# GpSimd's affine rows tile by tile, and another hand-written order of the stages, in a four-layer graph network kernel

## The chip, the cores and the metric

The kernel runs on one core of one Trainium2 chip. The metric is the device time of one execution in microseconds (us): the median of three runs, 3895.77 us before the change. Five engines matter: TensorE (PE; the loads of its weights are listed as PEld), VectorE (DVE), ScalarE (ACT), GpSimd (POOL), and SyncE (SP), which issues most DMAs.

## The reference

Sixteen graphs of N = 512 nodes with D = 256 features pass through four graph attention layers. Each layer's result is added to its input and normalised over the features.

```python
x = _layernorm(x + _L0_gnn_ref(x, adj, ...))   # scores s1_i + s2_j, leaky relu 0.1, masked softmax, attn @ hidden, elu
x = _layernorm(x + _L1_gnn_ref(x, adj, ...))   # three blocks: attention over x, then a 256 -> 1024 -> 256 gelu network
x = _layernorm(x + _L2_gnn_ref(x, adj, ...))   # as L0 with slope 0.2, and only the 16 largest weights of a row kept
x = _layernorm(x + _L3_gnn_ref(x, adj, ...))   # 8 heads of 32: q k^T masked softmax @ v, relu, @ Wo
# one block l of L1:
agg = einsum("bij,bjd->bid", softmax(mask(leaky(si[:, :, None] + sj[:, None, :] + attn_b[l]))), x)
h = layernorm(x + agg, g1[l], beta1[l])
x = layernorm(h + gelu(h @ W1[l] + b1[l]) @ W2[l] + b2[l], g2[l], beta2[l])
```

All is float32, and a layer norm of L1 has a gain and a shift for each feature ("affine").

## The kernel before

All weights stay in SBUF. A graph is one batch: its 512 nodes are four row tiles of 128, tiles 0 and 1 are half 0 and tiles 2 and 3 are half 1. Two slots, A and B, each have a full set of buffers, two PSUM banks `work` and two banks `acc`. The batches alternate between the slots, and the second part of one batch is interleaved with the first part of the next, so that one batch's dependences are covered by the other's work.

The interleaving is written out by hand in the list `HALF`. An entry names a part, a layer and stages: "middle" is the batch that goes through L0, L1.0, L1.1 and the start of L1.2; "ending" is the older batch in the other slot, in the rest of L1.2, in the norm L1, in L2 and L3; "starting" is the next batch of the older slot. One pass of the list is called a half here. A run has an opening pass, a loop of 7 iterations with two halves each (`to_a`, `to_b`), and a closing pass. Every engine walks the same list and executes the stages in which it has a part, in that order, with semaphores between the engines. So an entry's place decides the order on every engine separately: moving a stage past stages in which an engine has no part changes nothing on that engine.

Stages that matter below, with the engines that have a part in them:
- `hT0`, `hT1`: PE transposes the normed rows (L1067), ACT copies feature chunk 0 (L972) and DVE chunk 1 (L775) to SBUF. `xT0`, `xT1` do the same for a layer's input (ACT L911 or L908, DVE L630 or L627).
- `f100` to `f103`, `f110` to `f113`: a quarter of the first network's columns for half 0 and half 1. PE multiplies (L1174), ACT applies gelu out of the two `work` banks (L982). `f200` to `f213`: PE's second product (L1188).
- `bc`: PE spreads the source scores (L1126). `zs0`, `zs1`: ACT adds the target scores, two tiles each (L928). `mx0`, `mx1`: DVE masks two tiles with the row minimum or maximum (L651; L648 in L2), then does the leaky relu (L658) and the small L663. `exp0`, `exp1`: ACT (L942). `pT0` to `pT3`: PE transposes the weights (L1138), ACT (L950) copies even tiles and DVE (L711) odd ones. `agg0`, `agg1`: PE (L1152), and in L0 and L2 also ACT (L961, L963).
- `sum0`, `xsum0` and so on: DVE sums (L745, L754, L757, L784) and takes statistics, then GpSimd takes the reciprocal root (`rsqrt`, L503). `norm0`, `xnorm0`: DVE normalises (L732). `ha0`, `ha1` (into `R`) and `xa0`, `xa1` (into `X`): GpSimd multiplies by the gain and adds the shift (`affine`, L510 and L513), as soon as the norm is there. After `xa1` of L1.0 it also adds a shift to `X1` (L547).
- `sq0` to `sq7`, `sr0` to `sr7`: PE computes the scores of four heads in a stage `sq` (L1223); DVE masks two in `sq` and two in `sr` (L826). `ex`, `uT`, `pc`, `pv`: exponentials (ACT L1000), transposes (PE L1235, copied by ACT L1011 and DVE L837), outputs (PE L1254, ACT L1021). `load` starts the DMAs of the next batch (SP and GpSimd).

Of the kernel before, what the change touches and what calls it, by code (L numbers as in the profile page):

```python
# [9 lines left out]
ALU = mybir.AluOpType  # L10
# [47 lines left out]
def build(nc, x, adj, w0, a01, a02, attn_w, attn_b, w1, b1, w2, b2, g1, beta1, g2, beta2,  # L58
# [98 lines left out]
    with ExitStack() as ctx:  # L157
# [205 lines left out]
        def half_rows(half):  # L363
            return slice(half * HT, (half + 1) * HT)
# [107 lines left out]
        def _(pool):  # L472
# [32 lines left out]

            def affine(s, it, key, half, dst, gain, shift):
                l = L1K.index(key[:4])
                at = half_rows(half)
                pool.wait_ge(normed.sems[s], normed.value(it, key, half))
                pool.tensor_tensor(dst[:, at, :], HX[s][:, at, :], gain[:, l:l + 1, :].broadcast_to([P, HT, D]), ALU.mult)\  # L510
                    .then_inc(affine_half.sems[s], 1)
# [815 lines left out]
```

## Time and profile before

| | before |
|---|---|
| median of three runs | 3895.77 us (3891.89 to 3896.2) |
| time of the profiled execution | 3898.82 us |
| its span, first to last instruction | 3896.9 us |
| PE, DVE, ACT, POOL busy | 3453.9, 2408.7, 2204.8, 695.6 us |
| mean granted clock of TensorE | 0.946 of full |

The span is nearly the whole time, and the profiled execution is 3 us above the median. A busy share is an average over all stages; it does not say which engine is waited for in one of them.

### The profile page before, as it was taken

The page shows a single profiled execution, that of the slowest core. Times are in us where ns is not written, and L with a number is a line of the kernel's source. Part 1 is how long each engine was busy: PE and PEld are TensorE (multiplying, and loading weights), DVE is VectorE, ACT ScalarE, POOL GpSimd, SP SyncE. Part 2 cuts the span into 40 slices and gives each one's busy share as a digit, 9 for nine tenths or more (in the row PEclk, how much of TensorE's full clock was granted, in tenths as well). Part 3 has the DMA queues.
Part 4 walks back from the last instruction along what each step waited for, and adds up shares of the span by engine and source line. Part 5 has one row for each costly group of instructions (what it writes and reads, how often), then busy time and mean ns, then how long its engine had stood idle before and what let it go on. Part 6 is the DMA issues. An engine that isn't in the chain of part 4 may idle for free.

```text
span 3896.9 us, 60670 instructions
## 1 busy us (share of the span) xinstructions
PE 3453.9 (89%) x18816; PEld 2690.3 (69%) x18816; DVE 2408.7 (62%) x6661; ACT 2204.8 (57%) x4383; POOL 695.6 (18%) x684
## 2 busy tenths in 40 slices
PE   6789989898998989989898898989989899898976
PEld 5667767767777677777777677677767777677653
DVE  3366676666657566676666756566666666766554
ACT  2256556565564746556575564746646565565633
POOL 1211121121212111121121211112121121211110
PEclk8799999999999999999999999999999999999988
DMA  5000000000000000000000000000000000000000
GB/s 129 0 1 12 7 12 7 6 6 6 12 7 6 6 6 12 7 12 6 1 12 7 12 7 6 7 7 12 6 12 7 1 12 6 12 7 1 1 6 6
DMA packets 42354, 39.73 MB, mean 10 GB/s; under 512 B 10017, under 2 KB 40993, under 8 KB 42017
## 3 DMA queue, kind: packets, MB, share of 16 engines
q1 hardware_dynamic: 33568, 27.17, 2.4%
q0 software_dynamic: 8448, 8.39, 1.5%
q8 instruction: 172, 2.82, 0.3%
q14 instruction: 166, 1.35, 0.1%
HBM read 35.55 MB, written 8.39 MB: 11 GB/s over the span
## 4 chain that ended last, share of the span: by engine, by line
PE 48%; issue 33%; DVE 8%; ACT 5%; POOL 5%; DVEq 0%; DMA 0%; POOLq 0%; ACTq 0%; SPq 0%
PE acc L1188 7%; PE work L1174 7%; PE acc L1152 6%; PE work L1097 4%; PE acc L1223 4%; PE acc L1254 3%; POOL rstd L503 3%; PE acc L1235 3%; PE work L1203 2%; PE acc L1283 2%; PE work L1067 2%; PE work L1110 2%; ACT PT L1000 2%; PE work L1235 2%; PE work L1138 1%
## 5 line engine op out<-in xcount | busy, mean ns | idle before, releaser
L1174 PE MATMUL work<-XT,w_sb 128*128 128x256 f32 x3072 | 740.6, 389 | 79.6 <-ACT XT L972 60.9
L503 POOL TENSOR_TENSOR rstd<-var_eps,minus_half 128x2 f32<-128x2 f32 x320 | 233.5, 730 | 3027.9 <-DVE var_eps L727 3027.9
L1188 PE MATMUL acc<-w_sb,gT 128*128 128x256 f32 x3072 | 741.3, 389 | 0.0
L1174 PEld LDWEIGHTS work<-XT,w_sb 128*128 128x128 f32 x3072 | 565.6, 192 | 215.5 <-issue 60.1
L1188 PEld LDWEIGHTS acc<-w_sb,gT 128*128 128x128 f32 x3072 | 588.4, 196 | 101.2 <-issue 22.8
L982 ACT ACTIVATE gT<-work,b_sb 128x256 f32<-128x256 f32 x768 | 346.4, 473 | 227.0 <-PE work L1174 222.5
L1152 PE MATMUL acc<-X,PT 128*128 128x256 f32 x1536 | 359.8, 388 | 32.0 <-ACT PT L950 31.3
L1152 PEld LDWEIGHTS acc<-X,PT 128*128 128x128 f32 x1536 | 292.1, 194 | 86.9 <-issue 48.5
L711 DVE COPY PT<-work 128x512 f32<-128x512 f32 x160 | 110.2, 688 | 237.4 <-PE work L1138 234.7
L718 DVE BATCH_NORM_STATS2 stats<-R 128x6 f32<-128x256 f32 x640 | 240.9, 418 | 11.0
L1152 PE MATMUL acc<-V,PT 128*128 128x256 f32 x1024 | 234.7, 382 | 4.0 <-ACT PT L950 3.8
L982 ACT ACT_TABLE_LOAD x183 | 234.8, 1283 | 3.2
L920 ACT ACTIVATE V<-work 128x258 f32<-128x258 f32 (+1 forms) x192 | 74.1, 386 | 282.5 <-PE work L1097 282.5
L651 DVE CUSTOM_DVE_ANT_0 T<-T,pos 128x512 f32<-128x512 f32 x256 | 178.8, 735 | 63.1 <-ACT T L928 63.1
L658 DVE SCALAR_TENSOR_TENSOR T<-T 128x512 f32<-128x512 f32 x320 | 217.2, 684 | 0.0
L1152 PEld LDWEIGHTS acc<-V,PT 128*128 128x128 f32 x1024 | 192.8, 191 | 31.6 <-issue 4.6
L942 ACT ACTIVATE T<-T,neg_max 128x512 f32<-128x512 f32 x256 | 182.2, 713 | 55.2 <-DVE neg_max L663 51.4
L950 ACT ACTIVATE PT<-work 128x512 f32<-128x512 f32 x160 | 94.7, 592 | 207.7 <-PE work L1138 207.7
L1138 PE MATMUL work<-ident,T 128*128 128x128 f32 x1280 | 176.8, 278 | 31.2 <-ACT T L942 18.4
L928 ACT ACTIVATE T<-work,s 128x512 f32<-128x512 f32 x192 | 117.9, 688 | 144.5 <-PE work L1126 144.5
L1138 PEld LDWEIGHTS work<-ident,T 128*128 128x128 f32 x1280 | 152.7, 143 | 62.5 <-ACT T L942 25.0
L1000 ACT ACTIVATE PT<-PT,head_min 128x512 f32<-128x512 f32 x256 | 182.7, 715 | 0.5
(146 smaller groups left out, 6015.0 us busy)
## 6 DMA issues: line engine op xcount, KB each, us to landing
HX<-in_x SPq DMA_DIRECT2D x16, 512.0 KB, 3.9
pos<-in_adj POOLq DMA_DIRECT2D x16, 512.0 KB, 5.5
out<-X SPq DMA_DIRECT2D x32, 256.0 KB, 2.1
w_sb<-in_L_gnn_W SPq DMA_DIRECT2D x6, 1024.0 KB, 7.9
g_sb<-in_L_gnn_g SPq DMA_DIRECT2D x6, 128.0 KB, 4.7
c_sb<-in_L_gnn_beta SPq DMA_DIRECT2D x3, 128.0 KB, 4.3
PT<-in_L_gnn_b SPq DMA_DIRECT2D x3, 128.0 KB, 5.5
beta_sb<-in_L_gnn_beta SPq DMA_DIRECT2D x1, 384.0 KB, 7.7
```

Of the source, the lines that this page charges most:

```text
L503: pool.tensor_tensor(rstd[s][:, half_rows(half)], var_eps[s][:, half_rows(half)], minus_half[:], ALU.pow)\
L651: dve.tensor_tensor_reduce(T[s][:, t, :], T[s][:, t, :], pos[s][:, t, :], 1.0, HIGHEST, ALU.add, ALU.min, neg_row[s][:, t:t + 1]).then_inc ...
L658: dve.scalar_tensor_tensor(T[s][:, t, :], T[s][:, t, :], ALPHA[key], T[s][:, t, :], ALU.mult, ALU.max if key == "L2" else ALU.min).then_in ...
L718: last = dve.bn_stats(stats[s][:, t, :], R[s][:, t, :])
L942: act.activation(to, T[s][:, t, :], ACT.Exp, bias=neg_max[s][:, t:t + 1], scale=1.0 if key == "L2" else -1.0, accum_out=den[s][:, t:t + 1] ...
L982: act.activation(gT[s][:, f, :], u.bank[:, 0:HN], ACT.Gelu, bias=b1_sb[:, l, f:f + 1]).then_inc(u.evacuated, 1)
L1000: act.activation(z, z, ACT.Exp, bias=head_min[s][:, n:n + 1], scale=-1.0, accum_out=den3[s][:, m, half * HT + i, r:r + 1]).then_inc(exp_do ...
L1138: last = pe.transpose(u.bank[:, j * P:(j + 1) * P], T[s][:, t, j * P:(j + 1) * P], ident[:])
L1152: last = pe.matmul(acc[s][half][:, t % HT, :], PT[s][:, j, t * P:(t + 1) * P], src[s][:, j, 0:D], start=(j == 0 and t % HT == 0), stop=(j ...
L1174: last = pe.matmul(u.bank[:, 0:HN], w1_sb[:, l, c, f * P:(f + 1) * P], XT[s][:, c, half * HN:(half + 1) * HN], start=(c == 0), stop=(c == ...
L1188: last = pe.matmul(acc[s][half][:, i, :], gT[s][:, f, i * P:(i + 1) * P], w2_sb[:, l, f, :], start=(f == 0 and i == 0), stop=(f == FC - 1) ...
L1235: last = pe.transpose(use.bank[:, j * P:(j + 1) * P], score_tile(s, n)[:, j * P:(j + 1) * P], ident[:])
```

## The change

`affine` did each of its two steps for the two tiles of a half in one GpSimd instruction of 512 elements for each partition, with the gain or shift row broadcast; now each step is two instructions of 256, and the last of them signals. The shift of `X1` was one instruction of 1024 and is now four of 256. What is computed is the same. `HALF` holds the same stages in another order. The changed core:

```diff
-                pool.tensor_tensor(dst[:, at, :], HX[s][:, at, :], gain[:, l:l + 1, :].broadcast_to([P, HT, D]), ALU.mult)\
-                    .then_inc(affine_half.sems[s], 1)
+                for t in tiles(half):
+                    last = pool.tensor_tensor(dst[:, t, :], HX[s][:, t, :], gain[:, l, :], ALU.mult)
+                last.then_inc(affine_half.sems[s], 1)
                 pool.wait_ge(affine_half.sems[s], affine_half.value(it, key, half))
-                pool.tensor_tensor(dst[:, at, :], dst[:, at, :], shift[:, l:l + 1, :].broadcast_to([P, HT, D]), ALU.add)\
-                    .then_inc(affine_done.sems[s], 1)
+                for t in tiles(half):
+                    last = pool.tensor_tensor(dst[:, t, :], dst[:, t, :], shift[:, l, :], ALU.add)
+                last.then_inc(affine_done.sems[s], 1)
...
-                        pool.tensor_tensor(X1[s][:], X1[s][:], beta2_sb[:, L - 1:L, :].broadcast_to([P, NT, D]), ALU.add)\
-                            .then_inc(x1_shifted.sems[s], 1)
+                        for t in range(NT):
+                            last = pool.tensor_tensor(X1[s][:, t, :], X1[s][:, t, :], beta2_sb[:, L - 1, :], ALU.add)
+                        last.then_inc(x1_shifted.sems[s], 1)
```

The list, read engine by engine, changes at these places (m is "middle", e is "ending"; the rest of each engine's order stays):

| place | engine | order before | order after |
|---|---|---|---|
| 1 | PE | m L0 bc; e L1.2 f100 f101 hT1 f102 f103 f200 f110; m pT0; e f201 f111; m pT1 agg0 pT2 pT3; e f202 | e f100 f101; m bc; e hT1 f102 f103 f200; m pT0; e f110; m pT1 agg0; e f201 f111; m pT2; e f202; m pT3 |
| 1 | ACT | e f100; m zs0; e f101 hT1; m zs1; e f102 f103; m exp0 exp1; e f110; m pT0; e f111; m agg0 | e f100 f101 hT1; m zs0 zs1; e f102 f103; m exp0 exp1 pT0; e f110; m agg0; e f111 |
| 2 | ACT | e L2 exp0; m L1.0 hT0 ... f103; e exp1; m f110 f111 | m hT0; e exp0 ...; m f103 f110 f111; e exp1 |
| 2 | DVE | e L1 norm1; m L1.0 pT3 | m pT3; e norm1 |
| 3 | DVE | m L1.0 xnorm0; e L2 norm0; e L3 xT0; e L2 sum1; m L1.1 xT0; e L2 norm1 | e norm0; m xnorm0; e L3 xT0; e sum1; e norm1; m L1.1 xT0 |
| 3 | PE | e L3 xT0; m L1.1 xT0; m L1.0 f212; e L3 v0 | e xT0 v0; m xT0; m f212 |
| 3 | POOL | m L1.0 xa1; e L3 load | e load; m xa1 |
| 4 | PE | e uT2 uT3; m L1.1 pT2 pT3; e sq2 uT4 uT5; m agg1; e uT6; m hT0; e uT7; m f100; e sq3; m f101; e pv0; m hT1; e uT8; m f102 f103 | e uT2; m pT2; e uT3 sq2; m pT3; e uT4 uT5; m agg1; e uT6 uT7; m hT0; e sq3; m f100 f101 hT1; e pv0; m f102 f103; e uT8 |
| 4 | DVE | m pT3; e sq2; m sum0; e sr2; m norm0; e uT5; m hT0; e uT7; m sum1 norm1; e sq3 | e sq2; m pT3 sum0; e sr2; m norm0; e uT5 uT7; m hT0 sum1; e sq3; m norm1 |
| 4 | ACT | e ex6; m pT2; and m hT0; e ex10; m f100; e ex11; m f101 | m pT2; e ex6; and e ex10; m hT0; e ex11; m f100 f101 |
| 5 | PE | m L1.1 f212 f213; e sq7 pv2; later m L1.2 xT1; e uT28 | m f212; e sq7; m f213; e pv2; later e uT28; m xT1 |

A few more exchanges of neighbours go with these: on PE sq4 with m f201, on ACT v0 of L3 with m xT0, uT8 with f102 f103, and ex22 with f113.

## Rows read from the trace of the kernel before

**Rows 1.** The page, part 1: busy us, share of the span and instructions of each engine.
```profile
PE 3453.9 (89%) x18816; PEld 2690.3 (69%) x18816; DVE 2408.7 (62%) x6661; ACT 2204.8 (57%) x4383; POOL 695.6 (18%) x684
```

**Rows 2.** Windows (busy us of each engine, granted clock): one half; then two stretches in it.
```profile
core 0: us, PE busy (x) PEld busy (x) DVE busy (x) ACT busy (x) POOL busy (x), PEclk, DMA share, GB/s
1845.40:2081.10 235.70, 215.29 (x1177) 167.76 (x1175) 150.50 (x416) 139.15 (x275) 43.40 (x42) 0.95 0.03 8
...
1919.20:1926.00 6.80, 5.61 (x13) 4.55 (x14) 2.74 (x10) 3.30 (x7) 3.23 (x3) 0.50 0.01 2
1926.00:1932.80 6.80, 6.43 (x31) 5.11 (x30) 4.66 (x14) 3.85 (x8) 0.00 (x0) 1.00 0.01 2
```

**Rows 3.** Groups by line and shape: count, busy us, mean ns, idle before and its releasers.
```profile
L510 POOL TENSOR_TENSOR R<-HX,g_sb 128x512 f32<-128x512 f32 x96 | 121.9, 1270 | 91.8 <-DVE HX L732 89.3 <-DVE wg_sb L575 2.5
...
L547 POOL TENSOR_TENSOR X<-X,beta_sb 128x1024 f32<-128x1024 f32 x16 | 37.6, 2349 | 0.0
...
L982 ACT ACT_TABLE_LOAD x183 | 234.8, 1283 | 3.2
```

**Rows 4.** Single lines: shortest, median and longest duration in ns.
```profile
L648 DVE CUSTOM_DVE_ANT_0 T<-T,pos x64: 680/690/1748, 272.8 to 3778.2; 128x512 f32<-128x512 f32 x64
...
L651 DVE CUSTOM_DVE_ANT_0 T<-T,pos x256: 676/687/1537, 24.7 to 3707.1; 128x512 f32<-128x512 f32 x128
...
L732 DVE TENSOR_SCALAR X<-R,mean_var,rstd x256: 403/411/1426, 42.3 to 3893.8; 128x256 f32<-128x256 f32 x128
...
L658 DVE SCALAR_TENSOR_TENSOR T<-T x320: 672/685/694, 25.9 to 3779.6; 128x512 f32<-128x512 f32 x160
```

**Rows 5.** Timeline of place 1: start us, us, engine, line; idle before in brackets.
```profile
1850.98 1.26 ACT L928 ACTIVATE T<-work,V 128x512 f32<-128x512 f32 x2
...
1855.10 0.47 ACT L982 ACTIVATE gT<-work,b_sb 128x256 f32<-128x256 f32 x1 [0.18 <-PE work L1174]
...
1859.44 0.72 ACT L942 ACTIVATE T<-T,neg_max 128x512 f32<-128x512 f32 x1
...
1852.74 0.71 PE L1067 MATMUL work<-ident,HX 128*128 128x128 f32 x4 [0.45 <-ACT gT L982]
...
1864.21 1.99 PE L1174 MATMUL work<-XT,w_sb 128*128 128x256 f32 x8 [0.98 <-ACT gT L982]
```

**Rows 6.** Timeline of place 2.
```profile
1913.83 1.27 POOL L510 TENSOR_TENSOR R<-HX,g_sb 128x512 f32<-128x512 f32 x1 [0.85 <-DVE HX L732]
1914.14 1.51 DVE L648 CUSTOM_DVE_ANT_0 T<-T,pos 128x512 f32<-128x512 f32 x1 [0.39 <-ACT T L928]
1915.18 1.59 POOL L513 TENSOR_TENSOR R<-R,c_sb 128x512 f32<-128x512 f32 x1
...
1915.58 1.74 DVE L648 CUSTOM_DVE_ANT_0 T<-T,pos 128x512 f32<-128x512 f32 x1
...
1918.72 0.53 DVE L775 TENSOR_SCALAR XT<-work,g1t_sb,beta1t_sb 128x256 f32<-128x256 f32 x1
...
1920.39 6.47 PE L1174 MATMUL work<-XT,w_sb 128*128 128x256 f32 x16 [3.27 <-ACT XT L972]
```

**Rows 7.** Timeline of place 3.
```profile
1955.55 1.26 POOL L510 TENSOR_TENSOR X<-HX,g_sb 128x512 f32<-128x512 f32 x1
1955.62 2.69 DVE L732 TENSOR_SCALAR X<-R,mean_var,rstd 128x256 f32<-128x256 f32 x2 [0.26 <-POOL rstd L503]
...
1958.36 0.66 PE L1067 MATMUL work<-ident,X 128*128 128x128 f32 x4 [0.55 <-DVE X L732]
```

**Rows 8.** Timeline of place 4.
```profile
1992.48 1.27 PE L1235 MATMUL acc<-ident,PT 128*128 128x128 f32 x8 [0.93 <-DVE head_min L826]
...
1998.97 1.97 PE L1174 MATMUL work<-XT,w_sb 128*128 128x256 f32 x8 [0.45 <-ACT XT L972]
```

**Rows 9.** Timeline of place 5.
```profile
2046.65 1.93 PE L1254 MATMUL acc<-PT,V 128*32 128x256 f32 x32 [0.92 <-DVE head_min L826]
...
2050.13 1.33 PE L1235 MATMUL work<-ident,T 128*128 128x128 f32 x8 [0.95 <-DVE head_min L826]
```

More of the change, by code:

```diff
@@ L507, in affine @@
                 l = L1K.index(key[:4])
-                at = half_rows(half)
                 pool.wait_ge(normed.sems[s], normed.value(it, key, half))
-                pool.tensor_tensor(dst[:, at, :], HX[s][:, at, :], gain[:, l:l + 1, :].broadcast_to([P, HT, D]), ALU.mult)\
-                    .then_inc(affine_half.sems[s], 1)
+                for t in tiles(half):
+                    last = pool.tensor_tensor(dst[:, t, :], HX[s][:, t, :], gain[:, l, :], ALU.mult)
+                last.then_inc(affine_half.sems[s], 1)
                 pool.wait_ge(affine_half.sems[s], affine_half.value(it, key, half))
-                pool.tensor_tensor(dst[:, at, :], dst[:, at, :], shift[:, l:l + 1, :].broadcast_to([P, HT, D]), ALU.add)\
-                    .then_inc(affine_done.sems[s], 1)
+                for t in tiles(half):
+                    last = pool.tensor_tensor(dst[:, t, :], dst[:, t, :], shift[:, l, :], ALU.add)
+                last.then_inc(affine_done.sems[s], 1)
             def after_sum(half):
```

95 rows, old and new, of the table HALF are left out of this document.

## The prediction

> **What bounds the kernel now.** I read part 1 of the page first: PE is busy 3453.9 of 3896.9 us, 89%, and no other engine comes near [rows 1]. Then the windows of one half, from 1845.4 to 2081.1: 235.7 us, of which PE works 215.3, so about 20 us a half are PE's gaps; GpSimd works 43 [rows 2]. The pattern of this half stands 15 times in the run, so a microsecond saved on PE in it is 15 us, and a microsecond on any other engine is worth only what PE waited for it. Last come the timelines of the five places that the diff touches: what is to be seen there is the bracket behind a PE row, the gap and who ended it. PE's own instructions are the same before and after, so the sum is over gaps alone.
>
> The shared port shows in single lines: the mask L648 takes 690 ns at the median and 1748 at most, L651 687 and 1537, the norm L732 into X 411 and 1426 [rows 4]. The long ones lie beside an affine on GpSimd: at 1914.14 and 1915.58 two masks take 1.51 and 1.74 us beside L510 and L513 (0.82 and 1.05 too much) [rows 6], at 1955.62 two norms take 2.69 beside L510, where two of 411 ns are some 0.75 [rows 7]. With one in place 1 that is 4.6 us of DVE a half. DVE is busy 62%, so only what reaches PE counts.
>
> **GpSimd's pieces.** From 512 to 1024 elements an instruction grows from 1270 to 2349 ns [rows 3], 2.1 ns an element, which leaves 191 ns fixed; a piece of 256 is then about 0.73 us, an affine of four pieces 2.9 instead of 2.5, the shift of X1 2.9 instead of 2.35. For a half that is 10 affines and one shift, 10 x 0.38 + 0.6 = 4.4 us more GpSimd. Its cover: GpSimd idles over 190 us of the half [rows 2], L547 ends before DVE's next mask, and the readers of R and X come a feed-forward network later. I take 0; if that cover were gone, an affine would cost its reader 0.4 us. Two fewer table loads of 1283 ns a half on ACT [rows 3] (24 to 22 changes between exponential and gelu in its order: f100, ex11, f101 becomes ex11, f100, f101) are hidden too: sq3 and the waits for DVE stand last there. The move of L2's exp1 behind f111 lets ACT finish it and the copy of pT0 some 0.4 us before agg0 needs them, so 0, and at most +0.5. `load` ahead of xa1 puts 0.8 us of DMA issue in a wait of GpSimd: 0; xa1 is at most 0.1 us later.
>
> **Place 1 (+1.8 us a half, 0.5 to 2.5).** Before, ACT did zs0 (1.26 us) between the gelus of f100 and f101 [rows 5]; that cost PE 0.45 us before hT1 and, with the four exponentials, 0.98 before f111 [rows 5]. Both gaps go. Now zs0 stands ahead of the gelus of f102, with zs1: the first of them moves from 1855.10 to about 1856.1, PE has filled both banks and waits 1.0 before f103. The exponentials move from 1859.44 to 1860.5, and pT0, which now comes before f110 and not behind it, waits for the first: some 1.1. agg0 now comes ahead of f201 and f111 and waits for DVE's copy of pT1: 0.9. bc no longer covers the copies of hT0: 0.45. 1.0 + 1.1 + 0.9 + 0.45 - 0.45 - 0.98 = 2.0. ACT idles 0.18 just before that gelu [rows 5], so some is taken up, and I take 1.8. If ACT's idle slots took up all of zs0 it would be 0.5; above, 2.5.
>
> **Place 2 (-0.9, -1.9 to -0.4).** The longest gap of the half: f100 of L1.0 waits 3.27 us for ACT's copy of hT0 [rows 6], which stands behind L2's exp0, which waits for the stalled masks. Now the copy goes first. What is late next is DVE's own copy of hT0, still behind mx0: it started at 1918.72 and took 0.53 [rows 6], so f100 starts at 1919.35 and not 1920.39, -1.05. With pieces the lock is let go after 0.73: the two masks should wait 0.4 and 0.7 in place of 0.82 and 1.05, -0.8 more; but two more pieces are left and meet the two L658, which take 685 ns and at most 694 [rows 4] and so were never met: up to +1.4. Hence -1.9 to -0.4; I take -0.9, nearest to what the rows give with the stalls as they are. **The clock there (-0.3, -2.7 to 0).** From 1919.2 to 1926.0 the granted clock is 0.50, 1.2 GHz [rows 2], after that gap, and f100 and f101 take 6.47 us [rows 6] where eight records take 1.99 at full clock [rows 5]. If the shorter gap kept the clock up, up to 2.7 would come back; two microseconds of gap stay, and I take 0.3.
>
> The Trainium skill (SBUF — State Buffer, "Who interferes with whom") has a DVE instruction with two SBUF inputs blocked for the whole of a GpSimd instruction that reads SBUF, and the other way round. The masks of rows 6 agree: 1.51 and 1.74 us. L658 reads SBUF twice, so by this rule it would be blocked too, which no row here shows; place 2 would then give 0.4, not 0.9.
>
> **Place 3 (+0.3, -0.5 to +0.8).** DVE now does L2's norm0 before L1.0's xnorm0, so the norm no longer meets xa0's affine: 1.9 us of DVE go, but PE only waited 0.55 for it [rows 7]. L3 v0 now follows its xT0 at once; PE then waits for the copies, 0.75. The affine, 0.7 us later, now meets the two-input sums of L2 sum1: 0 to 0.6. I take +0.3.
>
> **Place 4 (+0.3, -0.9 to +0.6).** Gaps of 0.93 before uT4 and 0.45 before f100 [rows 8]. pT3 fills half of the first, but sq2 waits the same 0.5 longer for ACT's copy of uT2; sq3 covers hT0's copies, but waits itself for DVE's copy of uT7, behind norm0 and uT5, some 0.8.
>
> **Place 5 (-1.2, -1.4 to -0.6).** sq7 moves ahead of f213, whose 1.7 us cover DVE's masks: the 0.92 before pv2 goes. The 0.95 before uT25 stays, since sr7 is still behind xsum1 [rows 9], but that chain starts a little earlier.
>
> **Sum.** 1.8 - 0.9 - 0.3 + 0.3 + 0.3 - 1.2 = 0.0 us a half, 0 us in 15. The profiled execution took 3898.8 (span 3896.9); the median is 3 lower. So: no measurable change, 3896.
>
> **The rivals.**
> A, the stalls were worth more (chance 0.30). Place 2 gives all of its 1.9 and in a third of the halves the clock, 0.9; place 5 gives 1.4; places 3 and 4 cost 0.1 each; ACT takes up part of zs0 and place 1 costs 1.6. -2.4 x 15 = -36: 3860. For it: the 3.27 is the longest gap and falls on the engine with 89%. Against: the port stalls lay where PE had other work, as 2.69 us cost it 0.55 [rows 7].
> B, ACT's backlog in place 1 (0.22), slower. Place 1 costs 2.5, and three gaps in eight microseconds let the clock fall in some halves, 0.6; place 2 gives only 0.5: 2.5 + 0.6 - 0.5 + 0.3 + 0.3 - 1.2 = +2.0, x 15 = 30: 3926. It decides once the first gelu of f102 starts over 0.7 us later against hT1 than now. Against: ACT is busy only 139 of the 235.7 us [rows 2], so the place must be as tight as its timeline looks.
> C, more turns at the port (0.07), slower. Four pieces block four DVE instructions where two instructions blocked two: place 2 gives 0.4 and no clock, place 3 costs 0.8: 1.8 - 0.4 + 0.8 + 0.3 - 1.2 = +1.3, less what place 5's 1.4 adds, +1.1 x 15 = 16: 3912. The skill's rule above would bring this about.
>
> **Chances.** The forecast has 0.41. A measurement of this kernel tells 0.2%, 8 us, from no change; the forecast's own range is 3884 to 3908, and I put 0.28 of it within 8 us, 0.08 faster and 0.05 slower. Faster: 0.08 + 0.30 = 0.38; same 0.28; slower 0.05 + 0.22 + 0.07 = 0.34. The range takes in A and B but for the outer third of each: 3854 to 3928.
>
> **What would show it.** Place 1: PE gaps before f103, pT0 and agg0 of about 1 us each, and none before f111. Place 2: the gap before f100 near 2 us, ended by DVE and not ACT; L658 above 694 ns if it is blocked. Place 3: L732 never above 1 us. Place 5: no gap before pv2. ACT has about 30 fewer table loads. GpSimd is busy about 65 us longer. If PE's total gaps in a half fall by over 1 us the forecast is wrong towards A; if they grow by over 1, towards B.

## The result, and the profile after

The changed kernel takes 3890.89 us, the median of 20 runs (3883.49 to 3898.64), against 3895.57 of the kernel before in its own 20 (3890.6 to 3902.31). The ratio is 0.9986, with a 95% interval of 0.998 to 0.9993: it became faster by 0.14%, some 5 us. The profiled execution took 3893.6 us (span 3891.6), 5.2 less than the one of before.

Part 1 of the page after, to be read beside [rows 1]:

```profile
PE 3461.3 (89%) x18816; PEld 2700.0 (69%) x18816; DVE 2391.8 (61%) x6661; ACT 2160.8 (56%) x4353; POOL 776.3 (20%) x1052
```

PE does the same work, 7 us longer. ACT has 30 instructions fewer, its table loads. GpSimd has 368 more and works 80.7 us longer. The groups by line and shape show the pieces, against [rows 3]:

```profile
L510 POOL TENSOR_TENSOR R<-R,c_sb 128x256 f32<-128x256 f32 x192 | 156.2, 834 | 7.5
L506 POOL TENSOR_TENSOR R<-HX,g_sb 128x256 f32<-128x256 f32 x192 | 142.1, 761 | 100.7 <-DVE HX L730 98.2 <-DVE wg_sb L573 2.5
L510 POOL TENSOR_TENSOR X<-X,beta_sb 128x256 f32<-128x256 f32 x128 | 97.0, 778 | 5.0
L506 POOL TENSOR_TENSOR X<-HX,g_sb 128x256 f32<-128x256 f32 x128 | 90.5, 726 | 77.1 <-DVE HX L730 77.1
L545 POOL TENSOR_TENSOR X<-X,beta_sb 128x256 f32<-128x256 f32 x64 | 44.3, 723 | 0.0
```

In the two groups that are held up least a piece takes 723 and 726 ns on the mean, as the 0.73 us forecast; the second step into R takes 834, since some of its pieces are held up by DVE.

The windows after: the same half as in [rows 2], 1.1 us shorter here with PE's work 0.8 less, and two stretches at the start of L1.0's f100, the first at a granted clock of 0.76, so partly at the lower level (1.2 GHz), though the gap ahead of it is a third shorter.

```profile
1842.50:2077.10 234.60, 214.51 (x1177) 167.62 (x1175) 149.49 (x416) 136.70 (x274) 48.93 (x66) 0.96 0.03 8
1916.50:1923.50 7.00, 5.99 (x20) 4.52 (x20) 3.29 (x12) 4.66 (x10) 3.21 (x5) 0.76 0.00 0
1923.50:1930.50 7.00, 6.98 (x33) 6.03 (x33) 6.37 (x17) 2.40 (x6) 0.30 (x1) 1.00 0.01 2
```

**Place 1** after, from the timeline, against [rows 5]:

```profile
1850.56 2.41 ACT L926 ACTIVATE T<-work,V 128x512 f32<-128x512 f32 x4
...
1853.16 0.84 ACT L980 ACTIVATE gT<-work,b_sb 128x256 f32<-128x256 f32 x2 [0.18 <-ACT T L926]
1853.68 1.59 PEld L1172 LDWEIGHTS work<-XT,w_sb 128*128 128x128 f32 x8 [1.38 <-ACT gT L980]
1853.68 2.00 PE L1172 MATMUL work<-XT,w_sb 128*128 128x256 f32 x8 [0.97 <-ACT gT L980]
...
1858.37 0.66 PE L1136 MATMUL work<-ident,T 128*128 128x128 f32 x4 [0.96 <-ACT T L940]
...
1860.34 0.57 ACT L948 ACTIVATE PT<-work 128x512 f32<-128x512 f32 x1
...
1861.06 3.69 PE L1150 MATMUL acc<-V,PT 128*128 128x256 f32 x16
1861.23 0.69 DVE L709 COPY PT<-work 128x512 f32<-128x512 f32 x1 [2.01 <-PE work L1136]
```

zs0 and zs1 stand together (2.41 us), f103 waits 0.97 for a gelu and pT0 waits 0.96 for the first exponential, as forecast. agg0 has no bracket: it began 0.17 us before DVE began the copy of pT1.

**Place 2** after, against [rows 6]:

```profile
1911.77 1.86 POOL L506 TENSOR_TENSOR R<-HX,g_sb 128x256 f32<-128x256 f32 x2 [0.85 <-DVE HX L730]
1912.08 0.97 DVE L646 CUSTOM_DVE_ANT_0 T<-T,pos 128x512 f32<-128x512 f32 x1 [0.38 <-ACT T L926]
...
1912.98 1.21 DVE L646 CUSTOM_DVE_ANT_0 T<-T,pos 128x512 f32<-128x512 f32 x1
1913.72 2.19 POOL L510 TENSOR_TENSOR R<-R,c_sb 128x256 f32<-128x256 f32 x2
...
1914.18 1.14 DVE L656 SCALAR_TENSOR_TENSOR T<-T 128x512 f32<-128x512 f32 x1
...
1915.25 0.67 DVE L661 SCALAR_TENSOR_TENSOR neg_max<-neg_row 128x1 f32<-128x1 f32 x1
...
1916.58 0.53 DVE L773 TENSOR_SCALAR XT<-work,g1t_sb,beta1t_sb 128x256 f32<-128x256 f32 x1
...
1917.16 5.41 PE L1172 MATMUL work<-XT,w_sb 128*128 128x256 f32 x16 [2.10 <-DVE XT L773]
```

The two masks lose 0.28 and 0.52 us instead of 0.82 and 1.05, but now the first L656 (L658 before) loses 0.46 and even the one-column L661, elsewhere 0.15, loses 0.52: 1.78 in sum, where it was 1.87. f100 waits 2.10, ended by DVE's copy. Single lines (shortest, median, longest ns) show that such two-input instructions are held up after the change: L656, at most 694 before [rows 4], and L752 of place 3, whose maximum before was 694 too.

```profile
L656 DVE SCALAR_TENSOR_TENSOR T<-T x320: 673/684/1141, 25.0 to 3776.8; 128x512 f32<-128x512 f32 x160
...
L752 DVE SCALAR_TENSOR_TENSOR R<-T,R x64: 680/692/1127, 39.0 to 3798.0; 128x512 f32<-128x512 f32 x64
```

**Place 3** after, against [rows 7]. The two norms into X take 0.73, the gap before the transposes is gone, and a gap of 0.56 stands before v0. The affine now meets the two-input sum L752 (1.12 us), as the prediction expected:

```profile
1950.95 0.73 DVE L730 TENSOR_SCALAR X<-R,mean_var,rstd 128x256 f32<-128x256 f32 x2 [0.80 <-POOL rstd L498]
...
1953.07 0.60 PE L1065 MATMUL work<-ident,X 128*128 128x128 f32 x4
...
1953.90 1.86 POOL L510 TENSOR_TENSOR X<-X,beta_sb 128x256 f32<-128x256 f32 x2
1954.05 1.12 DVE L752 SCALAR_TENSOR_TENSOR R<-T,R 128x512 f32<-128x512 f32 x1
1954.24 1.96 PE L1095 MATMUL work<-wv_sb,XT 128*128 128x256 f32 x8 [0.56 <-DVE XT L628]
```

**Places 4 and 5** after, against [rows 8, 9]. The first three rows are sq2, uT4 and sq3; the last three are pv2, uT25 and uT28.

```profile
1986.92 0.70 PE L1221 MATMUL acc<-X,R 32*128 32x512 f32 x2 [0.88 <-ACT PT L1009]
...
1988.96 1.27 PE L1233 MATMUL acc<-ident,PT 128*128 128x128 f32 x8 [0.31 <-DVE head_min L824]
...
1995.83 0.70 PE L1221 MATMUL acc<-X,R 32*128 32x512 f32 x2 [0.63 <-DVE PT L835]
...
2043.02 1.93 PE L1252 MATMUL acc<-PT,V 128*32 128x256 f32 x32
...
2046.13 1.33 PE L1233 MATMUL work<-ident,T 128*128 128x128 f32 x8 [0.59 <-DVE head_min L824]
...
2048.82 0.66 PE L1233 MATMUL acc<-ident,PT 128*128 128x128 f32 x4 [0.48 <-DVE PT L835]
```

One half can mislead, so PE's instructions of 14 halves were matched with the list and each stage's gap averaged. A stage's gap is PE's idle time ahead of the stage's first instruction; idle time inside a stage counts in the stage's length. These are the stages whose mean gap moved by over 0.2 us, in us a half (agg0 of L0, which did not move, stands there because the prediction priced it):

| place | stage of PE: before -> after | net |
|---|---|---|
| 1 | L1.2 f100 0.09 -> 0.65; f103 0 -> 0.97; L0 pT0 0 -> 0.96; L1.2 hT1 0.45 -> 0; f111 0.98 -> 0; L0 agg0 0 -> 0 | +1.06 |
| 2 | L1.0 f100 3.27 -> 2.09 | -1.18 |
| 3 | L3 xT0 0.55 -> 0; L3 v0 0 -> 0.56 | +0.01 |
| 4 | L3 uT4 0.92 -> 0.31; L1.1 f100 0.45 -> 0; L3 sq2 0.39 -> 0.87; sq3 0 -> 0.63 | +0.05 |
| 5 | L3 pv2 0.92 -> 0; uT25 0.96 -> 0.59; uT29 0.56 -> 0.34; uT28 0 -> 0.48 | -1.03 |

PE's gaps fell from 20.99 to 19.94 a half, -1.05. The rest of the half, PE's work and the idle time inside stages, rose from 214.03 to 214.66: L1.0's f100 became 0.58 longer and L1.1's hT1 0.46 (0.24 of it idle time between its transposes), and others shorter. So a half went from 235.0 to 234.6. Fifteen times -0.41 is -6 us, and the two profiled executions differ by 5.2.

### The profile page after: what moved, and what is told of

It reads as the page before. It is cut to its first block, busy times and chain, and to the rows that moved or that the text cites. A ratio compares the mean times of both kernels' runs of the same rounds, so it can differ in the third digit from the quotient of the medians.

```text
span 3891.6 us, 61008 instructions
## 1 busy us (share of the span) xinstructions
PE 3461.3 (89%) x18816; PEld 2700.0 (69%) x18816; DVE 2391.8 (61%) x6661; ACT 2160.8 (56%) x4353; POOL 776.3 (20%) x1052
## 4 chain that ended last, share of the span: by engine, by line
PE 65%; issue 16%; DVE 8%; ACT 7%; POOL 2%; DVEq 0%; DMA 0%; ACTq 0%; POOLq 0%; SPq 0%
PE work L1172 15%; PE acc L1186 12%; PE acc L1150 9%; PE work L1095 5%; PE acc L1221 4%; PE acc L1252 3%; PE work L1201 2%; PE acc L1233 2%; PE work L1136 2%; PE acc L1281 2%; PE work L1065 2%; PE work L1108 2%; PE work L1233 2%; ACT PT L998 2%; ACT T L926 1%
## 5 line engine op out<-in xcount | busy, mean ns | idle before, releaser
L1150 PE MATMUL acc<-X,PT 128*128 128x256 f32 x1536 | 360.6, 390 | 32.4 <-ACT PT L948 31.6
L656 DVE SCALAR_TENSOR_TENSOR T<-T 128x512 f32<-128x512 f32 x320 | 224.0, 705 | 0.0
```

The costliest lines, as they stand in the source:

```text
L656: dve.scalar_tensor_tensor(T[s][:, t, :], T[s][:, t, :], ALPHA[key], T[s][:, t, :], ALU.mult, ALU.max if key == "L2" else ALU.min).then_in ...
L1150: last = pe.matmul(acc[s][half][:, t % HT, :], PT[s][:, j, t * P:(t + 1) * P], src[s][:, j, 0:D], start=(j == 0 and t % HT == 0), stop=(j ...
```

## The experiments

Ten kernels. Medians and ratios are against runs of the kernel before on the same chip; the gap and the length of a half are means of 14 halves of the profiled execution; the clock is the mean granted clock over a kernel's runs. Two cautions for reading the table. The ratio is not the quotient of the two medians, and the two differ by up to 0.12% (e8_late_mx0: 0.9843, and 0.9855 by the medians). And a profiled execution need not lie near the median: those of e1_pieces (3868.57 us) and e9_late_whole (3853.03) are the fastest of their kernels, so their halves read low. Neither column of profiled figures has an interval.

| kernel | median us | ratio (95%) | gaps a half | half | clock |
|---|---|---|---|---|---|
| before | 3895.57 | 1 | 20.99 | 235.0 | 0.947 |
| after | 3890.89 | 0.9986 (0.998 to 0.9993) | 19.94 | 234.6 | 0.947 |
| e1_pieces | 3885.35 | 0.9984 (0.9969 to 0.9999) | 20.42 | 232.9 | 0.946 |
| e2_order | 3892.09 | 0.9997 (0.9987 to 1.0007) | 20.45 | 234.2 | 0.948 |
| e3_place1_old | 3873.21 | 0.9946 (0.993 to 0.9961) | 19.05 | 233.3 | 0.949 |
| e4_places14_old | 3881.02 | 0.9967 (0.9956 to 0.9977) | 19.03 | 234.0 | 0.944 |
| e5_places25 | 3855.83 | 0.989 (0.9873 to 0.9907) | 19.20 | 232.4 | 0.949 |
| e6_agg0_waits | 3890.16 | 0.998 (0.9969 to 0.999) | 20.83 | 234.7 | 0.952 |
| e7_place5 | 3884.31 | 0.9968 (0.9955 to 0.9982) | 20.11 | 233.3 | 0.947 |
| e8_late_mx0 | 3840.84 | 0.9843 (0.9825 to 0.9861) | 17.01 | 231.1 | 0.952 |
| e9_late_whole | 3861.55 | 0.992 (0.9906 to 0.9933) | 18.22 | 232.1 | 0.949 |
| e10_late_alone | 3862.81 | 0.9914 (0.9899 to 0.9928) | 18.70 | 232.6 | 0.952 |

**e1_pieces: the pieces alone.** The list of before with GpSimd's three edits.

```diff
 HALF = the list of before
+ for t in tiles(half): last = pool.tensor_tensor(dst[:, t, :], HX[s][:, t, :], gain[:, l, :], ALU.mult)
```

> The order of before, with GpSimd's affine rows and the shift of X1 in pieces of 256 elements. Theory (the pieces alone do nothing for TensorE): the total number of turns at the shared port grows from two to four an affine, DVE's mask of L2 and its leaky relu are blocked in turn, and f100 of L1.0 starts no earlier; ratio to before 0.999 to 1.001, PE's gap before f100 of L1.0 3.0 to 3.6 us. Rival (the pieces are what made the changed kernel faster, by letting go of the port sooner): ratio 0.997 to 0.999, and that gap under 2.8 us.

Measured: 3885.35 us, 0.9984. Place 2 in its timeline:

```profile
1894.15 0.96 DVE L651 CUSTOM_DVE_ANT_0 T<-T,pos 128x512 f32<-128x512 f32 x1 [0.39 <-ACT T L931]
...
1896.24 1.14 DVE L661 SCALAR_TENSOR_TENSOR T<-T 128x512 f32<-128x512 f32 x1
...
1900.31 6.06 PE L1177 MATMUL work<-XT,w_sb 128*128 128x256 f32 x14 [3.17 <-ACT XT L975]
```

The masks are let go earlier and the leaky relu pays for it; the gap before f100 is 3.17, on the mean of the halves 3.18 instead of 3.27. So the pieces give 0.09 at place 2. Their main effect on the gaps is place 3: L3 xT0's 0.55 goes to 0, with no order changed. There the two norms lose less, as no two-input instruction is queued behind them:

```profile
1935.55 1.54 DVE L735 TENSOR_SCALAR X<-R,mean_var,rstd 128x256 f32<-128x256 f32 x2 [0.26 <-POOL rstd L503]
```

That is 1.54 us instead of 2.69 [rows 7]. The gap before f100 came out as the theory had it, the ratio as the rival had it: the pieces do gain, but not at the place that the rival named. Their 0.9984 is as much as the whole change gave (0.9986).

**e2_order: the order alone.** The list of after with GpSimd's whole rows.

```diff
 HALF = the list of after
- for t in tiles(half): last = pool.tensor_tensor(dst[:, t, :], ...)
+ pool.tensor_tensor(dst[:, at, :], HX[s][:, at, :], gain[:, l:l + 1, :].broadcast_to([P, HT, D]), ALU.mult)
```

> The order of after, with GpSimd's affine rows in whole instructions of 512 as before. Theory (the order is all of it, the pieces nothing or a small loss): ratio 0.997 to 0.9985, and PE's gap before f100 of L1.0 at 1.9 to 2.2 us, since DVE then loses 1.87 us in two long waits as in before. Rival (the pieces carry the gain): ratio 0.999 to 1.001.

Measured: 3892.09 us, 0.9997, not told apart from before, and no gain of 0.15% or more as the theory had it. The gap before f100 is 2.18, as expected: at place 2 the order gives 1.09 of the 1.18. The new list is worth little as a whole. L3 xT0's gap is 0 here too: the order takes the norm out of the affine's way, and pieces do the same, so both together take one 0.55 once, while the order's new gap before v0 (0.56) stays.

**e3_place1_old: after, with place 1 as before.**

```diff
-("ending", "L1.2", "hT0 ha0 sum1 norm1 f100 f101"), ("middle", "L0", "bc"), ("ending", "L1.2", "hT1"),
-("middle", "L0", "zs0 mx0 zs1"), ("ending", "L1.2", "ha1 f102 f103 f200"), ("middle", "L0", "exp0 mx1 exp1 pT0"), ...
+("ending", "L1.2", "hT0"), ("middle", "L0", "bc"), ("ending", "L1.2", "ha0 sum1 norm1 f100"),
+("middle", "L0", "zs0"), ("ending", "L1.2", "f101 hT1"), ("middle", "L0", "mx0"), ("ending", "L1.2", "ha1"), ...
```

> The changed kernel with only place 1 (L0 of the middle batch beside the feed-forward network of L1.2) back in the order of before. Theory (place 1 costs 1.0 us a half, as the segment from v1 to agg1 of L0 went from 32.5 to 33.5 us): 15 us less than the changed kernel, ratio to before 0.994 to 0.996, and that segment at 32.5. Rival (the segment pays back what the one before it gained, so that nothing is lost by it): ratio 0.998 to 0.9995.

Measured: 3873.21 us, 0.9946, as expected; the intervals of this and after (0.998 to 0.9993) are apart. The ratio fell by 0.40%, 15.6 us, 1.04 a half; the gaps of place 1 say 1.06. The five gaps of place 1 that had moved go back to their values of before, and the stretch from v1 to agg1 of L0 takes 32.4 us again, for 33.5. Place 1 costs what its gaps say, within the interval (6 us either way); that the two agree to 0.02 is chance, since the mean clock differs too (0.949 for 0.947).

**e4_places14_old: and place 4 as before.**

```diff
-("ending", "L3", "ex6 uT3 ex7 sq2"), ("middle", "L1.1", "pT3"), ("ending", "L3", "uT4 ex8"), ...
+("ending", "L3", "ex6 uT3"), ("middle", "L1.1", "pT2 pT3"), ("ending", "L3", "ex7 sq2 uT4"), ...
```

> The changed kernel with places 1 and 4 (L0 beside L1.2, and L1.1's attention beside the first heads of L3) in the order of before; places 2, 3 and 5 in the new one. Theory (place 4 costs 0.7 us a half, as the segment from agg0 to f210 of L1.1 went from 50.4 to 51.15 us): another 10 us less than with place 1 alone put back, ratio to before 0.991 to 0.994. Rival (that 0.7 us is the clock and stretches of records, not the order): the same time as with place 1 put back, within 0.1%.

Measured: 3881.02 us, 0.9967, slower than e3_place1_old by 7.8 us, with the gaps equal (19.05 and 19.03). Within place 4 the stretch from L1.1's agg0 to its f210 fell from 51.15 to 50.43 us, so by its own rows place 4 costs 0.7 a half. What outweighed it is not in the gaps: the mean clock is 0.944 instead of 0.949, and in the profiled execution the lower level was granted for some 445 us instead of 400. Both expectations missed, the 10 us less and the same time. The order of place 4 is thus not priced by this run's time.

**e5_places25: only places 2 and 5 new, with pieces.**

```diff
 e4_places14_old, and place 3 as before:
-("ending", "L2", "sum0 norm0 agg1"), ("middle", "L1.0", "xnorm0 xa0 f210 f211"), ("ending", "L3", "xT0"), ("ending", "L2", "sum1"), ("ending", "L3", "v0"), ...
+("ending", "L2", "sum0"), ("middle", "L1.0", "xnorm0 xa0"), ("ending", "L2", "norm0 agg1"), ("middle", "L1.0", "f210 f211"), ("ending", "L3", "xT0"), ...
```

> GpSimd's rows in pieces; the order of after only in places 2 and 5, that of before in places 1, 3 and 4. Theory (the segments add up: before's 32.5 us in place 1, 12.0 in place 2, 10.7 in place 3 as the pieces alone gave it, 50.4 in place 4, 13.5 in place 5): PE's gaps 18.2 us a half against 19.0 with place 1 alone put back and 21.0 before, ratio 0.990 to 0.994. Rival (the time follows the granted clock and not the gaps, as the run with places 1 and 4 put back was slower than that with place 1 alone, at the same 19.0 us of gaps): ratio 0.9945 to 0.998, with more than 430 us of the run at half clock.

Measured: 3855.83 us, 0.989, 35 us less than after by the medians. xT0 and v0 both have no gap (pieces have cleared the first, the old order keeps the second); the stretch from L1.0's f210 to L3's qk0 is 10.67 us, against 11.47 in e4_places14_old and in after, and 11.44 in before. With pieces, the order of place 3 was a loss of 0.8 a half: all that the pieces had gained there. Those 0.8 are 12 us, but the ratio fell by 0.77% against e4_places14_old, 30 us, and the gaps of all stages together did not fall (19.20 for 19.03, where 18.2 was expected); the clock went from 0.944 to 0.949. So the stretches came out as the theory had them, the ratio came out below both ranges, and the larger part of this step's time is not explained by the order of place 3.

**e6_agg0_waits: after, with the wait that I had priced.** PE waits for the copies of both pT0 and pT1 ahead of L0's agg0.

```diff
+                    if key == "L0" and half == 0:
+                        both = Use(s, it, f"pT {key}", 1)
+                        pe.wait_ge(both.evacuated, both.turn + 1)
                     for t in tiles(half):
                         u = Use(s, it, f"pT {key}", t)
                         pe.wait_ge(u.evacuated, u.turn + 1)
```

> The changed kernel with one wait more on TensorE: agg0 of L0 waits for the copies of both of its tiles before its first product, not for each ahead of its own tile. Theory (the term of the prediction for agg0, 0.9 us, was not there because only the first tile's copy is waited for): a gap of 0.8 to 1.1 us before agg0 that the changed kernel does not have, the segment v1 to agg1 at 34.3 to 34.6 us and not 33.5, ratio to before 1.001 to 1.004. Rival (DVE's copy of pT1 comes in time anyway): no gap, segment 33.5, ratio 0.998 to 0.9995.

Measured: 3890.16 us, 0.998; the timeline:

```profile
1861.02 0.69 DVE L709 COPY PT<-work 128x512 f32<-128x512 f32 x1 [2.00 <-PE work L1136]
...
1861.76 3.72 PE L1153 MATMUL acc<-V,PT 128*128 128x256 f32 x16 [0.79 <-DVE PT L709]
```

The gap is there, 0.78 on the mean of 14 halves where I had put 0.9, and the segment takes 34.4 us as expected. So the working of that term was right for a kernel in which one wait covers both tiles; the kernel's loop waits for tile t just ahead of tile t's own eight records, and the first eight (1.9 us) cover DVE's copy of the second. The time did not rise by the 12 us that 15 gaps make, so the ratio missed the theory's 1.001 to 1.004: this kernel ran at a mean clock of 0.952 where after had 0.947. In the profiled executions L1.0's f100 takes 2.42 us on the mean here and 3.09 in after, with the same gap of 2.09 ahead of it, which gives back 0.67 of the 0.78. I come back to that below.

**e7_place5: before, with place 5 alone.**

```diff
-("ending", "L3", "ex27"), ("middle", "L1.1", "f213"), ("ending", "L3", "sq7 pv2"), ("middle", "L1.1", "xsum1"), ...
-("middle", "L1.2", "xT1"), ("ending", "L3", "uT28 uT29 uT30 uT31 rb0 rt1"), ...
+("ending", "L3", "ex27 sq7"), ("middle", "L1.1", "f213 xsum1"), ("ending", "L3", "pv2 uT24 ex28 pc2 sr7 uT25"), ...
+("ending", "L3", "ex31 rr1 rt0 uT28"), ("middle", "L1.2", "xT1"), ("ending", "L3", "uT29 uT30 uT31 rb0 rt1"), ...
```

> The kernel before with nothing but place 5 in the new order (sq7 ahead of f213, uT28 ahead of xT1). Theory (sq7's masks are covered by f213): the segment from f212 of L1.1 to rb0 13.5 us and not 14.45, ratio 0.994 to 0.9965. Rival (what is gained is given back at proj0 and the start of the next half, behind DVE and ACT): segment 13.5 but the one after it 0.5 or more longer, ratio 0.998 to 1.000.

Measured: 3884.31 us, 0.9968, 13 us below before on its chip (3897.28), 0.86 a half; gaps -0.88 in all, of which place 5's own are -1.03. pv2's gap is 0, uT25's fell by 0.37, and uT28, which no longer has xT1 ahead of it, waits 0.48 for DVE's copy. The segment takes 13.5 us as expected, and the next one is not longer (26.4 for 26.6), against the rival; the ratio lies just above the theory's range.

**e8_late_mx0: e5_places25, with L2's masks out of the affine's way.** mx0 goes on DVE behind the copies of both hT0 and hT1, exp0 on ACT behind f103.

```diff
-("ending", "L2", "mx0 zs1"), ("middle", "L1.0", "hT0 ha0"), ("ending", "L2", "exp0"),
-("middle", "L1.0", "sum1 norm1 f100 f101 hT1 ha1"), ("ending", "L2", "mx1"), ("middle", "L1.0", "f102 f103 f200"),
+("ending", "L2", "zs1"), ("middle", "L1.0", "hT0 ha0 sum1 norm1 f100 f101 hT1 ha1"), ("ending", "L2", "mx0 mx1"),
+("middle", "L1.0", "f102 f103"), ("ending", "L2", "exp0"), ("middle", "L1.0", "f200"),
```

> As the kernel with the new order in places 2 and 5 and pieces, and beyond it L2's mx0 is moved on VectorE behind hT1 of L1.0 and its exp0 on ScalarE behind f103, so that the masks meet no affine and DVE's copy of hT0 goes at once; two table loads a half more. Theory (the gap before f100 of L1.0 is DVE's copy behind the blocked masks): that gap 0.6 to 0.9 us and not 2.1, another 1.2 us a half, ratio 0.985 to 0.990. Rival (L2's top-16 chain, now later, becomes the wait, before pT0 or pT1 of L2): a new gap of over 1 us there and a ratio no better than 0.991.

Measured: 3840.84 us, 0.9843: the best kernel of this study, 1.57% below before and 1.4% below after. Its timeline at place 2:

```profile
1892.41 1.41 POOL L514 TENSOR_TENSOR R<-R,c_sb 128x256 f32<-128x256 f32 x2
...
1894.04 0.56 ACT L974 ACTIVATE XT<-work,beta1t_sb,g1t_sb 128x256 f32<-128x256 f32 x1 [1.25 <-PE work L1069]
1894.26 0.54 DVE L777 TENSOR_SCALAR XT<-work,g1t_sb,beta1t_sb 128x256 f32<-128x256 f32 x1 [3.41 <-PE work L1069]
...
1894.86 3.72 PE L1176 MATMUL work<-XT,w_sb 128*128 128x256 f32 x16 [0.64 <-DVE XT L777]
```

And its window there (columns as in [rows 2]):

```profile
1893.60:1900.40 6.80, 5.94 (x28) 4.28 (x27) 4.01 (x12) 4.28 (x7) 2.63 (x5) 1.00 0.01 2
```

DVE had idled 3.41 us when the transposes were there, so its copy goes at once, beside ACT's. The gap is 0.64, the two copies and nothing else, and f100 and f101 take 3.72 us at a granted clock of 1.00, where the half of [rows 6] shows 6.47 at 0.50. The list pays 0.9 a half later, inside L2's agg0, which grows from 3.62 to 4.49 us. The top-16 chain on DVE now comes later, so DVE's copy of pT1 is not there when the first tile's eight records are done:

```profile
1914.75 1.89 PE L1154 MATMUL acc<-V,PT 128*128 128x256 f32 x8
...
1916.55 0.67 DVE L713 COPY PT<-work 128x512 f32<-128x512 f32 x1
...
1917.28 2.00 PE L1154 MATMUL acc<-V,PT 128*128 128x256 f32 x8 [0.64 <-DVE PT L713]
```

It is the wait of e6_agg0_waits at another place, 0.61 on the mean. It stands inside a stage, so the table's 17.01 does not hold it. This is the rival's chain at less than the rival's price; the ratio lies just below the theory's range, and inside it by the medians.

**e9_late_whole: e8_late_mx0 with whole rows.**

```diff
 HALF = the list of e8_late_mx0
- for t in tiles(half): last = pool.tensor_tensor(dst[:, t, :], ...)
+ pool.tensor_tensor(dst[:, at, :], HX[s][:, at, :], gain[:, l:l + 1, :].broadcast_to([P, HT, D]), ALU.mult)
```

> The fastest kernel so far (new order in places 2 and 5, L2's mx0 behind hT1 and exp0 behind f103) with GpSimd's affine rows whole, as before. Theory (with mx0 out of the way the pieces serve place 3 alone, where the norm of L2 is blocked by xa0's affine): the gap before xT0 of L3 back at 0.55 us, place 3 at 11.4 and not 10.7 us, all other segments the same but for the clock, 8 to 12 us of the run at the same granted clock, ratio 0.985 to 0.989. Rival (the pieces serve nothing here, what they gave alone was the clock): ratio within 0.1% of that kernel's 0.984 at the same clock.

Measured: 3861.55 us, 0.992: the pieces are worth 0.77% here (0.9843 to 0.992), 30 us; by the quotients of the medians it is 0.6%, 23 us. Either is more than the theory's 8 to 12 us and the rival's 0.1%. The gap before f100 is 0.64 either way. What comes back is place 3's stall:

```profile
1932.69 1.26 POOL L509 TENSOR_TENSOR X<-HX,g_sb 128x512 f32<-128x512 f32 x1
1932.76 2.69 DVE L731 TENSOR_SCALAR X<-R,mean_var,rstd 128x256 f32<-128x256 f32 x2 [0.26 <-POOL rstd L502]
...
1935.51 0.66 PE L1066 MATMUL work<-ident,X 128*128 128x128 f32 x4 [0.55 <-DVE X L731]
```

That is 0.77 us a half (gap 0.55, duration 0.22), 12 of the 30. All gaps together grew by 1.21, 18 us. The mean clock is lower too (0.949 for 0.952); whether that makes up the rest, and whether the pieces have to do with it, these runs don't show.

**e10_late_alone: before with whole rows, with place 2 as in e8_late_mx0 only.**

```diff
 HALF = the list of before
-("ending", "L2", "zs0 mx0"), ("middle", "L1.0", "agg1"), ("ending", "L2", "zs1 exp0"), ("middle", "L1.0", "hT0 ... hT1 ha1"), ...
+("ending", "L2", "zs0"), ("middle", "L1.0", "agg1"), ("ending", "L2", "zs1"), ("middle", "L1.0", "hT0 ... hT1 ha1"), ("ending", "L2", "mx0 mx1"), ...
```

> The kernel before, rows whole, places 1, 3, 4 and 5 in the order of before, place 2 new and in it L2's mx0 behind hT1 and exp0 behind f103. Theory (the gap of 3.27 us before f100 is the masks blocked at the port plus two engines' copies queued behind them): gap 0.6 to 0.8 us, place 2 down from 12.9 to 9.5 us, with 0.9 us given back by two more table loads in the stretch after it, ratio 0.988 to 0.992. Rival (the gap was mostly the latency of hT0's norm and copies, and comes back elsewhere in L1.0): ratio 0.995 to 0.999.

Measured: 3862.81 us, 0.9914, as expected, 32 us below before on its chip (3894.55), more than the pieces (0.9984) or place 5 (0.9968) gave alone. The gap before f100 is 0.64 here too:

```profile
1903.14 3.07 PE L1174 MATMUL work<-XT,w_sb 128*128 128x256 f32 x13 [0.64 <-DVE XT L775]
```

The two long masks of [rows 6] and what stood behind them cost PE 2.6 us a half. Moving ACT's exp0 behind the copy gives 1.09 of that (e2_order); the rest goes when DVE's masks no longer stand between the affine and PE's next need (2.09 to 0.64, e5_places25 to e8_late_mx0). To cut the affine into pieces gave 0.09 there. How much of the 2.6 is the masks' stall and how much their mere place in the queue no run separates: none has the masks where they were and no affine beside them.

## Why the prediction was wrong

It said no change, 3896 us; the kernel is 5 us faster. The measured time lies inside the range of 3854 to 3928, and the miss is small beside it. That the sum came within 0.4 us a half is in part luck: it holds 0.9 for a wait that is not there, and it is 0.9 too low on the clock at place 2, and these two nearly cancel.

**Place 1, +1.8 forecast, +1.06 measured: the step that failed.** Its waits before f103 (1.0 forecast, 0.97), pT0 (1.1, 0.96) and the uncovered copies of hT0 (0.45, 0.56) came, and the two old gaps of 0.45 and 0.98 went. The 0.9 before agg0 did not come: measured 0. I took agg0 as one consumer of both copies, and the wait sits inside the loop over tiles, as e6_agg0_waits shows by making it what I had priced: 0.78. Without that term place 1 is 1.0 + 1.1 + 0.45 - 0.45 - 0.98 = 1.1, and the sum, its other terms as they were, is 1.1 - 0.9 - 0.3 + 0.3 + 0.3 - 1.2 = -0.7, -10 us: a forecast of faster.

**Place 2, -0.9 forecast, -1.18 in the gap.** The order's part, put at -1.05, came as -1.09 (e2_order) with the releaser that I named. Pieces gave the rest and no more: DVE's copy of hT0 began 5.70 us after the start of the norm before (1913.02 to 1918.72) and 5.62 after (1910.96 to 1916.58). The masks' saving and the new stall of the leaky relu cancel, as the range -1.9 to -0.4 allowed.

Rival C's mechanism is real: L656 reads two operands from SBUF and took 1.14 us beside an affine. The Trainium skill (SBUF — State Buffer, "Who interferes with whom") says that a DVE instruction with two SBUF inputs contends with a GpSimd instruction that reads SBUF, and the trace agrees, with 1141 ns at most against 694 before. C's price did not come: it had place 2 give 0.4, with 0.8 back from the masks and 1.4 lost on the two L658. Measured, the masks gave back 1.07, and one L656 and one L661 lost 0.98; the second L656 took 0.67 and met nothing.

**The clock there, -0.3 forecast, +0.58 measured: the other step that failed.** I read one half, in which f100 ran at the lower level, and took it for all 15. In the 14 halves of the kernel before, f100 took 2.7 us or more in 5 and 1.97 in the other 9. In after it is 3.4 to 3.7 in 10 of 14, though its gap is shorter. With the same gap of 2.09 it is long in 5 of 14 in e3_place1_old, in 4 in e6_agg0_waits and in 2 in e5_places25, and with the gap of 3.27 in 3 of 14 in e7_place5. Each count is of one execution. With a gap of 0.64 it is 1.99 in all 42 halves of e8, e9 and e10. So between gaps of 3.27 and 2.09 the gap says nothing of this clock, and only the far shorter one went with the upper level each time.

**Place 3, +0.3 forecast, 0 in gaps.** The new gap before v0 was put at 0.75 and is 0.56; the norm's stall is gone as forecast. That the pieces alone would have removed it (e1_pieces) I had not seen.

**Place 4, +0.3 forecast, +0.05 in gaps and +0.7 in length.** sq2's 0.48 and sq3's 0.63 took back the 1.06 of uT4 and f100; besides, hT1 takes 0.46 longer, with a wait between its own four transposes, which the table of gaps does not hold.

**Place 5, -1.2 forecast, -1.03 in gaps.** pv2's 0.92 is gone; uT25 gained 0.37 by the chain that I named; uT28 lost 0.48, which I had not priced, and uT29 gained 0.22.

**The small items held**: 30 fewer table loads, a free piece of 0.73 us, L732 (now L730) into X at 415 ns at most. GpSimd is busy 80.7 us longer, not 65, since its pieces are held up by DVE too. None of PE's waits in after is put down to GpSimd, so the longer pieces cost PE nothing directly.

**Sum.** Forecast 0.0; gaps measured +1.06 - 1.18 + 0.01 + 0.05 - 1.03 = -1.09, the whole half -1.05, and the rest of the half gives back 0.63, so a half is 0.41 shorter. The prediction's premise that its sum can go over gaps alone, as PE's instructions are the same, did not hold: their lengths changed by as much as half the gain. The gaps fell by over 1 us, which the prediction had named as the sign towards rival A. A's reasons, though, were the full 1.9 and the clock of place 2, and neither came.

**What stays open.** The 1.05 us of gaps are worth 16 us in 15 halves, and the time fell by 5. The half of the profiled executions has the difference as longer instructions, f100's at the lower clock level first. Why after has that level at f100 in 10 of 14 halves, and other kernels with the same gap in 2 to 5, no run shows. A straight line of time over gaps through the twelve kernels (13 us for each us of gap a half, where 15 would be expected) leaves a scatter of some 7 us, more than the change under study is worth.

## What to carry to other kernels

When an operation of one engine stalls another at a shared port, look for what is queued behind the stalled one and move that, or the stalled one, first; cutting the blocker into pieces moves the stall on where a two-input instruction comes next (place 2: 1.87 to 1.78 us), and shortens it where none does (place 3: two norms in 1.54 us instead of 2.69). Read where the wait stands in the code of the consumer (ahead of the loop or in it) before a wait is priced, and count a clock effect in as many halves as show it. A list that changes at five places is five changes: place 5 and the pieces gained by themselves, place 1 lost, place 3 lost 0.8 us a half beside the pieces, and place 2 (by its gap) gained; place 4 stays without a price. Keeping the gains led to a kernel 35 us faster than the changed one, and moving the masks as well to one 50 us faster.

## What the runs showed of the hardware that I had not expected

**The granted clock is another quantity for each kernel.** Over 159 executions of all kernels, the time of an execution against its own kernel's mean goes with its mean granted clock: 3.0 us less for each 0.001, with a correlation of -0.88. That size is plausible: 0.001 of 3900 us is 3.9 us of full clock, and PE is busy 89% of it, which makes 3.5 by this estimate. But the mean clock also differs between kernels, from 0.944 (e4_places14_old) to 0.952 (e6_agg0_waits, e8_late_mx0), by more than one kernel's own mean moves from chip to chip (before: 0.946 to 0.947), and nothing in the gaps orders it: e6_agg0_waits has 0.9 us more gaps a half than after, and a higher clock. At 3.0 us for 0.001 this is worth up to 24 us, as much as most edits here, and e6's 0.0046 over after is 14 us, about the price of its gap. This is how I read its unmoved time, beside the shorter f100 of its profiled execution; it is an argument from the slope, not a run. Across the twelve kernels, bringing all to one clock makes the agreement of time with gaps no better (a correlation of about 0.9 either way), so the slope found within a kernel may not hold between kernels. What sets a kernel's clock stays open.

**The port stalls reach small and unlikely instructions.** L661 works on one column and took 0.67 us instead of 0.15; GpSimd is stopped in turn, two pieces taking 1.86 and 2.19 us at place 2 where they take 1.41 in e8_late_mx0.
